# A score pipeline in which an item's row maxima end six positions ahead of its weights, with new orders within a step and a shorter tail

### Which function is being tuned?

```python
x = x + attn0(layernorm(x))      # 16 heads of 8, softmax over 256 keys, biases
x = x + ffn(layernorm(x))        # per sequence: 8 small autoencoders, argmin of the loss picks an adapter
x = x + attn1(layernorm(x))      # 16 heads of 8, rope, causal softmax
x = x + mix(layernorm(x))        # r = sigmoid(xr @ Wr.T); k = relu(xk @ Wk.T)**2; r * (k @ Wv.T)
                                 # xr, xk mix each token with the one before it
```

### What was edited?

The maxima of an item now end `GAP = 6` positions before its first weights, whatever the layer: `scored(p)` looks up which item and chunk stand at position `p`. The splitting, transposing and carrying of the maxima move later in the tables; in layer 0 the SyncE queue now sends `store_parts` before `carry_max`, and the values' projection comes before the maxima's transposition. The mix items move one step forward, `LAST_STEP` falls by one, and the steps behind the last item get a table of their own, in which a mix item's first projection goes to another bank. The FFN's loss takes its last term from VectorE's addition in place of a matmul, and the memset of `vpad` moves out of the beginning. A cut of the diff:

```diff
+    def scored(self, p):
+        for k in (1, 2, 3):
+            it = self.item(k)
+            if it:
+                c = self.start() + p - (self.start(k) - GAP - it.layer.NA)
+                if 0 <= c < it.layer.NA:
+                    return it, c
+        return None, None
...
-FIRST_STEP, LAST_STEP = -5, 2 * NB + 4
+GAP = 6
+FIRST_STEP, LAST_STEP = -5, 2 * NB + 3
...
 AT (layer 0):  SPLIT 0 -> 10, TMAX 5 -> 12, MOVE_MAX 6 -> 13, V 13 -> 9, MOVE_V 14 -> 10, TOUT 7 -> 6, DIVIDE 8 -> 7
 AT (layer 1):  SPLIT 3 -> 6, TMAX 6 -> 8, MOVE_MAX 7 -> 9, RSTD 6 -> 7, F_RSTD 2 -> 4, M_RSTD 8 -> 2,
                F_UP 7 -> 8, F_UPDATE 8 -> 9, TBACK 9 -> 10, M_V 1 -> 2, M_STATS 2 -> 0, STATS 0 -> 1,
                M_CENTRE 1 -> 4, M_MIXED 4 -> 6
+AT (behind the last item): M_STATS=0, M_MIXED=1, M_CENTRE=3, M_GATE=4, M_DELTA=0, M_RSTD=1, M_SQUARE=0,
+                M_ACT=2, M_MOVE_X=4, M_KR=1, M_V=2, M_TX=3, PV_AFTER=3
...
+        def kr_bank(S):
+            return bank_a[0] if S.table() == 2 else mt
...
             def step(S):            # SyncE
                 if S.item(LOAD):
                     load_stacks(S.item(LOAD))
-                if S.mix(-5):
-                    store_result(S.mix(-5))
-                if S.item(CARRY):
-                    carry_max(S.item(CARRY))
-                if S.ffn(-4):
-                    load_adapter(S.ffn(-4))
-                if S.item(PROJECT):
+                if S.mix(-4):
+                    store_result(S.mix(-4))
+                if S.ffn(-4):
+                    load_adapter(S.ffn(-4))
+                if S.kind() == 0 and S.item(PROJECT):
+                    store_parts(S.item(PROJECT))
+                if S.item(CARRY):
+                    carry_max(S.item(CARRY))
+                if S.kind() == 1 and S.item(PROJECT):
                     store_parts(S.item(PROJECT))
...
-                    if scored and p < scored.layer.NA:
-                        score_a(scored, p)
+                    scored, c = S.scored(p)
+                    if scored:
+                        score_a(scored, c)
...
-                nc.vector.tensor_copy(f_negloss[:, n, :], mt[0:1, 0:E]).then_inc(f_loss_moved, 1)
+                nc.vector.tensor_tensor(f_negloss[:, n, :], mt[0:1, 0:E], w["neg_bias_loss"][:, :], ALU.add)\
+                    .then_inc(f_loss_moved, 1)
...
-                nc.tensor.matmul(mt[0:1, 0:E], w["ones"][0:1, 0:1], w["neg_bias_loss"][:, :],
                                  start=False, stop=True).then_inc(f_loss_in_psum, 1)
```

More of the change, by code:

```diff
@@ L68, in kind, with table, start @@
         return 1 if self.g >= NB else 0
+    def table(self):
+        return 2 if self.g > 2 * NB else self.kind()
+    def start(self, k=0):
+        g = self.g + k
+        return 16 * min(g, NB) + 12 * max(g - NB, 0)
+    def scored(self, p):
[6 more added lines that the diff above has]
+        return None, None
     def remainder(self):
@@ L146 @@
 GW = HE + P + 1
-FIRST_STEP, LAST_STEP = -5, 2 * NB + 4
+GAP = 6
+FIRST_STEP, LAST_STEP = -5, 2 * NB + 3
 AT = (
-    dict(F_GRAM=2, TX=1, LAST_PV=2, F_TX=3, QK=4, TMAX=5, F_LOSS=5, TOUT=7, F_UP=8, TBACK=10,
-         F_H=11, Y=12, V=13, F_DOWN=15, PV_AFTER=3, M_KR=None, M_TX=None, M_V=None,
-         STATS=2, F_MOMENTS=3, CENTRE=4, COSINES=6, ROPE_SUM=7, F_EXPERT=6, DIVIDE=8, F_UPDATE=9,
+    dict(F_GRAM=2, TX=1, LAST_PV=2, F_TX=3, QK=4, F_LOSS=5, TOUT=6, F_UP=8, V=9, TBACK=10,
+         F_H=11, Y=12, TMAX=12, F_DOWN=15, PV_AFTER=3, M_KR=None, M_TX=None, M_V=None,
+         STATS=2, F_MOMENTS=3, CENTRE=4, COSINES=6, ROPE_SUM=7, F_EXPERT=6, DIVIDE=7, F_UPDATE=9,
@@ L155 @@
          F_STATS=10, F_BIAS=12, UPDATE=13, F_CENTRE=14,
          M_MIXED=None, M_GATE=None, M_CENTRE=None, M_STATS=None,
[L157 to L164, removed]
-         M_MOVE_X=9, ROUND1=9, MOVE_BACK=10, M_ACT=10, ROUND2=11, F_RELU=11,
-         REST2=0, M_DELTA=1, F_RSTD=2, SPLIT=3, SINES=5, RSTD=6, M_RSTD=8, REST1=10, BIAS=11),
+         F_HID=0, MOVE_X=2, OUT=3, F_MOVE_X=4, MOVE_Q=5, MOVE_K=6, SWAP=5, ROUND1=7, ROUND2=9, MOVE_BACK=10,
@@ new lines @@
+         F_RELU=13, MOVE_V=10, MOVE_MAX=13, M_ACT=None, M_SQUARE=None, M_MOVE_X=None,
+         SPLIT=10, RSTD=3, BIAS=12, SINES=6, REST1=8, REST2=10, F_RSTD=12, M_RSTD=None, M_DELTA=None),
+    dict(TX=0, F_DOWN=1, F_GRAM=1, F_TX=2, M_V=2, LAST_PV=2, QK=3, F_LOSS=3, V=4, TOUT=6, TMAX=8, F_UP=8, M_TX=8,
+         TBACK=10, M_KR=9, F_H=10, Y=11, PV_AFTER=3,
+         M_STATS=0, STATS=1, F_STATS=1, M_CENTRE=4, F_MOMENTS=2, M_GATE=3, M_MIXED=6, F_EXPERT=4, COSINES=5,
+         F_CENTRE=6, DIVIDE=7, ROPE_SUM=8, F_UPDATE=9, CENTRE=9, F_BIAS=11, UPDATE=11,
+         M_SQUARE=0, MOVE_X=1, F_HID=2, OUT=3, F_MOVE_X=3, SWAP=4, MOVE_Q=4, MOVE_K=4, MOVE_V=5, MOVE_MAX=9,
+         M_MOVE_X=9, ROUND1=9, MOVE_BACK=10, M_ACT=10, ROUND2=11, F_RELU=11,
+         REST2=0, M_DELTA=1, F_RSTD=4, SPLIT=6, SINES=5, RSTD=7, M_RSTD=2, REST1=10, BIAS=11),
@@ new lines @@
+    dict(dict.fromkeys(("TX", "F_DOWN", "F_GRAM", "F_TX", "LAST_PV", "QK", "F_LOSS", "V", "TOUT", "TMAX", "F_UP",
+                        "TBACK", "F_H", "Y", "STATS", "F_STATS", "F_MOMENTS", "F_EXPERT", "COSINES", "F_CENTRE",
+                        "DIVIDE", "ROPE_SUM", "F_UPDATE", "CENTRE", "F_BIAS", "UPDATE", "MOVE_X", "F_HID", "OUT",
+                        "F_MOVE_X", "SWAP", "MOVE_Q", "MOVE_K", "MOVE_V", "MOVE_MAX", "ROUND1", "MOVE_BACK", "ROUND2",
+                        "F_RELU", "REST2", "F_RSTD", "SPLIT", "SINES", "RSTD", "REST1", "BIAS")),
+         M_STATS=0, M_MIXED=1, M_CENTRE=3, M_GATE=4, M_DELTA=0, M_RSTD=1, M_SQUARE=0, M_ACT=2, M_MOVE_X=4,
+         M_KR=1, M_V=2, M_TX=3, PV_AFTER=3),
@@ L522, in step @@
             def step(S):
-                at = AT[S.kind()]
+                at = AT[S.table()]
                 it, last = S.item(0), S.item(DONE)
@@ L547, in step @@
                         rest2(S.remainder())
-                    if p == at["M_DELTA"] and S.mix(-4):
-                        difference(S.mix(-4))
+                    if p == at["M_DELTA"] and S.mix(-3):
+                        difference(S.mix(-3))
                     if p == at["BIAS"] and S.item(SCORE) and not S.item(SCORE).layer.causal:
                         add_bias(S.item(SCORE))
-                if S.g < FIRST_STEP + 3:
-                    ones_under_keys(S.g - FIRST_STEP + 1)
+                if 0 < S.g - FIRST_STEP < 4:
+                    ones_under_keys(S.g - FIRST_STEP)
             def ones_under_keys(n):
@@ L697, in m_move_x, with m_activate @@
                 nc.scalar.activation(m_xnT[:, 1:1 + T], m0[:, 0:T], ACT.Copy).then_inc(m_xnT_ready, 1)
-            def m_activate(m):
+            def m_activate(m, S):
+                if m.before(1):
+                    act.wait_ge(m_act_ready, m.before(1).count())
                 act.wait_ge(m_kr_in_psum, m.count())
-                nc.scalar.activation(m_relu[:, :], mt[:, 0:T], ACT.Relu).then_inc(m_relu_ready, 1)
+                nc.scalar.activation(m_relu[:, :], kr_bank(S)[:, 0:T], ACT.Relu).then_inc(m_relu_ready, 1)
                 if m.before(1):
                     act.wait_ge(m_gated_ready, m.before(1).count())
-                nc.scalar.activation(m_tanh[:, :], mt[:, T:2 * T], ACT.Tanh, scale=0.5).then_inc(m_tanh_ready, 1)
+                nc.scalar.activation(m_tanh[:, :], kr_bank(S)[:, T:2 * T], ACT.Tanh, scale=0.5).then_inc(m_tanh_ready, 1)
             def m_square(m):
@@ L738, in step @@
                         move_back(S.item(DONE))
[L739 to L744, removed]
+                    if p == at["M_ACT"] and S.mix(-3):
+                        m_activate(S.mix(-3), S)
+                    if p == at["M_SQUARE"] and S.mix(-4):
+                        m_square(S.mix(-4))
+                    if p == at["M_MOVE_X"] and S.mix(-2):
+                        m_move_x(S.mix(-2))
                     if p == at["ROUND2"] and head:
@@ L942, in step @@
             def step(S):
-                at = AT[S.kind()]
-                scored, head, done = S.item(SCORE), S.item(PROJECT), S.item(DONE)
+                at = AT[S.table()]
+                head, done = S.item(PROJECT), S.item(DONE)
                 for p in range(positions(S)):
-                    if scored and p < scored.layer.NA:
[L947 to L951, removed]
+                    scored, c = S.scored(p)
+                    if scored:
+                        maxima(scored, c)
+                    if p == at["M_MIXED"] and S.mix(-3):
+                        m_mix(S.mix(-3))
+                    if p == at["M_GATE"] and S.mix(-4):
+                        m_gate(S.mix(-4))
                     if p == at["F_STATS"] and S.ffn(-2):
@@ L955, in step @@
                         f_moments(S.ffn(-4))
-                    if p == at["M_CENTRE"] and S.mix(-3):
-                        m_centre(S.mix(-3))
+                    if p == at["M_CENTRE"] and S.mix(-2):
+                        m_centre(S.mix(-2))
```

(65 more changed lines are left out.)

### Where does the old version spend its time?

How to read it: one execution, slowest core, us unless ns; L and a number is a source line. 1 busy time by engine, 2 the same in 40 slices (tenths; PEclk the granted TensorE clock), 3 DMA queues, 4 the chain that set the end, 5 groups by cost and what they waited for, 6 DMA issues and landing times. The chain is left out here.

```text
span 1206.5 us, 37399 instructions
## 1 busy us (share of the span) xinstructions
PE 1143.2 (95%) x13196; PEld 818.0 (68%) x13196; DVE 964.8 (80%) x2399; ACT 815.5 (68%) x1793; POOL 597.3 (50%) x1131
## 2 busy tenths in 40 slices
PE   3999999999999999999999999999999999999995
PEld 2456677677777777776666666777777777777763
DVE  5878888888888888878876676998888889888844
ACT  2278767777777777777766565777777777777672
POOL 4323233232332332323333556777778878777661
PEclk9999999999999999999999898999999999999996
DMA  5855443433434334344343243554454545544400
GB/s 144 214 142 144 102 110 93 101 94 91 112 89 101 98 86 113 89 102 100 83 105 78 63 108 72 125 125 118 104 123 112 121 113 125 123 114 111 96 12 23
DMA packets 113708, 126.08 MB, mean 104 GB/s; under 512 B 15697, under 2 KB 103922, under 8 KB 104306
## 3 DMA queue, kind: packets, MB, share of 16 engines
q1 hardware_dynamic: 113090, 123.41, 42.5%
q10 hardware_dynamic: 432, 0.27, 0.1%
HBM read 84.32 MB, written 37.75 MB: 101 GB/s over the span
## 5 line engine op out<-in xcount | busy, mean ns | idle before, releaser
L579 ACT ACTIVATE probs<-b 128x512 f32<-128x512 f32 x896 | 529.8, 597 | 308.9 <-PE b L1076 305.6
L766 DVE TENSOR_REDUCE negmax<-a 128x2 f32<-128x512 f32 (+1 forms) x896 | 601.5, 683 | 140.7 <-PE a L1053 135.2
L1053 PE MATMUL a<-kstack,qstack 72*128 72x256 bf16 (+1 forms) x2048 | 355.4, 266 | 14.5 <-DMA kstack<-parts_scratch 11.0
L1076 PE MATMUL b<-qstack,kstack 75*128 75x256 bf16 (+1 forms) x2048 | 345.7, 260 | 2.1 <-ACT probs L579 0.9
L1053 PEld LDWEIGHTS a<-kstack,qstack 72*128 72x128 bf16 x2048 | 174.8, 99 | 125.8 <-DVE negmax L766 48.4
L1099 PE MATMUL o<-probs,vpad 128*32 128x256 f32 (+1 forms) x4096 | 249.2, 361 | 0.3
L447 POOL TENSOR_SCALAR_AFFINE_SELECT probs<-probs 128x256 f32<-128x256 f32 (+1 forms) x384 | 189.6, 500 | 100.2 <-ACT probs L579 96.3
L1076 PEld LDWEIGHTS b<-qstack,kstack 75*128 75x128 bf16 x2048 | 183.0, 98 | 28.2 <-ACT probs L579 4.0
L1099 PEld LDWEIGHTS o<-probs,vpad 128*32 128x32 f32 x4096 | 110.0, 110 | 80.2 <-issue 17.5
L458 POOL TENSOR_TENSOR resid<-qk,parts 128x512 f32<-128x512 f32 x64 | 74.0, 1156 | 181.6 <-ACT parts L628 181.2
L1050 PE MATMUL a<-mask,ident_bf 128*128 128x256 bf16 (+1 forms) x384 | 120.1, 313 | 1.5 <-DMA kstack<-parts_scratch 0.9
(11 more groups left out here) (133 smaller groups left out, 1709.7 us busy)
## 6 DMA issues: line engine op xcount, KB each, us to landing
qstack<-parts_scratch SPq DMA_DIRECT2D x192, 192.0 KB
kstack<-parts_scratch SPq DMA_DIRECT2D x192, 192.0 KB
parts_scratch<-parts SPq DMA_DIRECT2D x64, 384.0 KB, 2.6
parts_scratch<-parts SPq DMA_DIRECT2D x64, 128.0 KB, 2.5
out_dram<-x_sb SPq DMA_DIRECT2D x32, 128.0 KB, 7.0
x_sb<-in_x_dram SPq DMA_DIRECT2D x7, 512.0 KB, 4.2
qstack<-maxT SPq DMA_DIRECT2D x64, 24.0 KB
w_late<-in_w_late_dram SPq DMA_DIRECT2D x2, 672.5 KB, 6.0
```

What stands on the lines that cost most here:

```text
L579: nc.scalar.activation(probs[:, layer.probs_at(it.n, c), :], bank_b[c % 2][:, :], ACT.Exp)\
L766: nc.vector.tensor_reduce(out=negmax[:, it.n % 2, qt, heads[0]:heads[-1] + 1], in_=bank_a[c % 2][:, :].rearrange("p (h k) -> p h k", k=key ...
L1053: mm = nc.tensor.matmul(ps[:, i * keys:(i + 1) * keys], qstack[0:KROWS, it.n, h * T + qt * P:h * T + qt * P + P], kstack[0:KROWS, it.n, h ...
L1076: mm = nc.tensor.matmul(bank_b[c % 2][:, i * nq:(i + 1) * nq], kstack[0:KROWS + MROWS, it.n, h * T + kt * P:h * T + kt * P + P], qstack[0: ...
```

### How fast was the old version?

| What | Value |
|---|---|
| Median of 3 runs | 1209.03 us (1203.69 to 1210.2) |
| Profiled execution, its own time | 1208.28 us |
| Its span in the profile | 1206.5 us |
| TensorE (PE) busy | 1143.2 us, 95% |
| TensorE weight load (PEld) busy | 818.0 us, 68% |
| VectorE (DVE) busy | 964.8 us, 80% |
| ScalarE (ACT) busy | 815.5 us, 68% |
| GpSimd (POOL) busy | 597.3 us, 50% |
| PE busy, 70 to 640 us (layer 0) | 568.36 of 570.00 us |
| PE busy, 640 to 750 us (change of layers) | 101.90 of 110.00 us |
| PE busy, 750 to 1125 us (layer 1) | 363.22 of 375.00 us |
| PE busy, 1180 to 1206.5 us (the end) | 12.99 of 26.50 us |

### What did the forecast say?

The prediction took TensorE as the bound, so gains could come only at its gaps: 24 us, less waits of 6 us and about 1 us, left 17 us. It forecast 1192 us, with 1177 to 1212 us as the range.

### Did it help?

Slower: a run takes 2.1% more time than it did.

The changed kernel takes 1232.22 us (median of 4 runs, 1230.33 to 1235.37) against 1206.37 us of the kernel before (now the median of 4 runs): a ratio of 1.0214, 95% interval 1.0173 to 1.0256. It is slower by about 26 us. The profiled spans are 1229.9 and 1206.5 us.

The account below looks back on a forecast made before the run.

Parts of the forecast that it names:

- What bounds the kernel: Whole kernel: TensorE bounds it, busy in nearly all of layer 0, with about 12 us of gaps in layer 1.
- The loss: Waits for carried maxima, issued behind the store of the parts: 0.2 us per step, 6 us over 32 steps, 1 in layer 1.
- The counterexample: Layer 0: carried rows miss the beginning of each of 32 steps by about 1.2 us, 38 us, giving 1223 us; no separate chance.
- The gains: TensorE's gaps at the end, in the mix, at the change of layers and at the start, plus the dropped matmul: 24 us.
- From the last attention's update to the last result: Behind the last item: one mix item fewer, the rest may overlap with another bank for its first projection; gain 8 us.
- The mix's wait for its squared input: Values' matmul of the mix, standing one position later: about 7 us gained of 13.8 us waited.
- the up-projection's wait for the division: FFN's up-projection at the change of layers, standing later: about 4 us gained of 7.9 us waited.
- the dropped loss matmul: FFN's loss: one matmul fewer, worth perhaps 2 us.
- step 0 begins: Start: ten positions of scores for maxima alone, paced by VectorE, move under the weights' stage; gain 3 us.
- The sum: Whole kernel: 24 us of gains, less 6 us and about 1 us of waits, leaves 17 us, predicting 1192 us.

### Why was the prediction wrong?

**Main cause.** In each step of layer 0 the first weights' matmul waits about 0.9 us for the row maxima of its item, which arrive late: 29.0 us between 70 and 640 us and 42.1 us over the whole span, in a kernel that lost 26 us (1232.22 against 1206.37 us, ratio 1.0214). They are late because the table puts ScalarE's move of the transposed maxima at position 13, behind an exponential that has to wait for its scores. With that one move at position 12 and nothing else changed, the kernel took 1202.98 us against 1203.09 us of the kernel before (ratio 0.9994), and the wait in layer 0 fell to 5.0 us.

**What bounds the kernel: right.** The prediction took TensorE as the bound, and it has no slack in layer 0. It was busy for 568.36 of 570 us there before and for 538.38 us after. Most steps of layer 0 took 18.8 us before and 19.8 us after: a wait of 0.9 us in a step is paid in full and is not made up later.

**The loss: named, mis-sized, and with a wrong reason.** The prediction let the carry leave as soon as the store's two issues were done and counted 0.2 us of waiting in a step, 6 us for layer 0 and 1 us for layer 1. This is the step that failed. It asked only when SyncE would be free, and not when the rows to be carried would be ready. In the trace of the changed kernel SyncE is free at 577.45 us, and the rows are ready at 579.01 us: the transposition ends at 577.03, then ScalarE works off two exponentials and a gap of 0.71 us between them, and only then moves the rows. The prediction also expected the 512 KB of stores ahead of the carry to delay it. With the store sent after the carry the kernel still took 1.0183 of the time before, with 26.5 us of waiting in layer 0: the stores are not the reason. Moved one position sooner, with the stores still ahead of the carry, the rows were in time. The carry of 24 KB needs 2.76 us from the beginning of its issue to the matmul that waits for it, 0.87 us of it the issue. The Trainium skill, "DMA: Bandwidth & Descriptors", section "Anatomy of one DMA — SWDGE (gpsimd) path", describes a fixed part of about 2.0 us for a DMA issued by GpSimd, most of it the confirmation of the write. The 1.89 us behind the issue here are of that size, on SyncE's queue; what they consist of no run shows.

**The counterexample was the case.** The strongest way to the other side, as written, was that the carried rows miss the beginning of each of layer 0's 32 steps by 1.2 us, at 1223 us. They missed it by 0.9 us, and the time was 1232 us. That the size came near is partly luck: the prediction gave no cause for this lateness beyond the stores ahead of the carry, and worked out neither case link by link.

**It is the move's place and not the lead's length.** With the lead at seven positions in place of six, and the later links where they were, the kernel took 1.0163 of the time before, and the wait in layer 0 was 28.3 us: the split was done 0.3 us sooner, and its result waited for the transposition's position.

**The gains: there, and covered by what was left of the stall.** From the last attention's update to the last result it takes 13.8 us in place of 20.9: 7.1 us gained, where 8 were forecast. The mix's wait for its squared input fell from 13.8 to 1.3 us, where 7 us of gain had been forecast, and the up-projection's wait for the division from 7.9 to 0.6 us, where about 4 had been. What the dropped loss matmul is worth (2 us in the forecast) no run shows by itself. One wait was put at nothing and came: the values' projection, now ahead of the maxima's transposition, waits 4.1 us in all for the division.

The span can be split at SyncE's first load of a step (us; the figures are differences of the times of these loads, from one execution of each kernel):

| Stretch | before | changed | move at position 12 |
|---|---|---|---|
| begin to step 0 | 54.8 | 52.5 | 52.7 |
| steps 0 to 5 | 101.5 | 111.8 | 106.0 |
| steps 6 to 29 | 452.2 | 478.0 | 456.9 |
| steps 30 to 59 | 519.0 | 514.0 | 509.4 |
| step 60 to the end | 79.1 | 73.6 | 75.9 |

Outside the steps 0 to 29 the changed kernel is 12.8 us shorter, although 13.1 of its 42.1 us of waits for the carry lie there; with the move at position 12 it is 14.9 us shorter, with 11.0 us of such waits. Both give an estimate of 25.9 us of gains without these waits, against the 24 forecast. It is a rough one: the runs with the move at position 12 alone range from 1198.49 to 1212.73 us.

With the move at position 12 the kernel is yet only level with the one before. It still waits 16.0 us for the carry over its whole span, 6.7 of them at step 0, so that step 0 begins only 2.1 us sooner, where 3 us had been forecast. The steps 0 to 29 take 9.2 us more than before, and 8.0 of these are recorded waits: 5.0 us for the carry, mostly in steps 1 to 3, and 3.0 us of the values' projection for the division (the kernel before has 0.9 us of waits in these steps). Most of the steps 6 to 29 are as long as before, 18.8 us. About 2 us stay open.

**The sum.** The same sum with the 42.1 us of waits measured, in place of the 7 us forecast, goes from the span before of 1206.5 us over 24 us of gains to 1224.6 us; the span was 1229.9. So the mis-sized wait accounts for 35 of the 40 us between the forecast and the result. About 5 us are left over. The place to look is steps 0 to 29, which take 36.1 us more than before: 29.0 us of that are waits for the carry and 3.0 us the new wait for the division, and about 4 us are not explained by any run.

### What carries over to other kernels?

When a lead between two stages is shortened, write down the chain link by link with the queue of each engine: ready, position in the queue, duration, next link; the latest link decides, and it may stand on an engine that looks idle enough. A small move behind a large instruction that itself waits costs that instruction's wait as well; ahead of it, it may cost nothing. On an engine without slack, multiply even a wait of less than a microsecond by the number of steps before calling it small.

### What was not expected of the hardware?

One run had ScalarE's move of the maxima one position later than the changed kernel, at position 14 of a layer 0 step. It took 1325.65 us. The waits for the carry were about 1.9 us in a step, and the granted clock fell to 0.91 and 0.85 in two long stretches of layer 0 (160 to 400 and 400 to 600 us): mean values between full speed and the lower level of 1.2 GHz. With waits of 0.9 us it was 1.00 there. So one microsecond more of waiting in a step lengthened the span by 93.9 us, of which 27 us are recorded waits. The length of the wait alone does not decide it: up to 259 us ten waits of 1.84 to 2.42 us were followed by pairs of matmuls at 0.39 us, and from 281 to 688 us waits of the same length by pairs at about 0.61 us. What made the difference is not shown, and it is one run. The Trainium skill, "TensorE: Matmul & The Clock Gate", section "HAM oscillation — how this bites in real kernels", describes matmuls that start at the low clock again after each wait for a DMA. Between 281 and 688 us this trace agrees in kind; outside that stretch it does not.
